# Loads asked for at other times in a graph transformer layer, and four additions on another engine

### What does this kernel compute?

```
def gat_conv(x, src, dst, W, att_src, att_dst, bias, heads, out_ch):
    h = (x @ W).reshape(N, heads, out_ch)
    a_src = jnp.einsum('nhc,hc->nh', h, att_src)
    a_dst = jnp.einsum('nhc,hc->nh', h, att_dst)
    e = jax.nn.leaky_relu(a_src[src] + a_dst[dst], NEG_SLOPE)
    ...
    alpha = ex / (s[dst] + 1e-16)
    out = jax.ops.segment_sum(h[src] * alpha[:, :, None], dst, num_segments=N)
    return out.reshape(N, heads * out_ch) + bias
...
xn = layernorm(x)
x = x + log_softmax(gat2(relu(gat1(xn)))) + mix(xn)
x = x + ffn(layernorm(x))
```

### What was edited?

In the projection, the x of the pair after next is asked for between the two stores of h1 of a pair, where before the x of the next pair was asked for ahead of them; and the transposes of the edge lists stand behind the first product. In layer 1, the rows of a pair of heads are asked for behind the shift rows of that pair, a pair later than before, and the first of these shift rows wait for all weights of head 0. In layer 2, the bias of the graph network is loaded ahead of the ten tiles of `f.mix`, the FFN's two biases have a semaphore of their own, which VectorE doesn't wait for, and GpSimd does four of the ten additions; the other six stand between the passes that add the bias.

```diff
+            def next_x(u):
+                for i in range(2):
+                    t = 2 * u + i
+                    sp.wait_ge(xn_ready, t - 1)
+                    by_rows(sp, x_loaded, xs[i][:, :], x[t * R:(t + 1) * R, :])
+
+            next_x(1)
             for u in range(U):
-                if u + 1 < U:
-                    for i in range(2):
-                        t = 2 * u + 2 + i
-                        sp.wait_ge(xn_ready, t - 1)
-                        by_rows(sp, x_loaded, xs[i][:, :], x[t * R:(t + 1) * R, :])
                 for i in range(2):
+                    if i == 1 and u + 2 < U:
+                        next_x(u + 2)
                     t = 2 * u + i
                     sp.wait_ge(h1_out, 2 * t + 2)
...
             turn(0)
             turn(1)
-            pe.wait_ge(edges_float, 1)
-            for j in range(2):
-                for r in range(ROWS):
-                    last = pe.transpose(p_cnt[j][0:R, 128 * r:128 * r + RW[r]], rowf[0:RW[r], j, r, :], ident[0:RW[r], 0:RW[r]])
-                last.then_inc(edges_T, 1)
             for slot in range(SEGS * U):
...
+                if slot == 0:
+                    turn_edges()
...
             if first:
-                by_rows(sp, h1_loaded, haug[:, 1, :, :].rearrange("p t w -> p (t w)"), h1_dram[1].rearrange("r t w -> r (t w)"))
                 for u in range(1, PAIRS):
                     sp.wait_ge(exponents_ready, (2 * u - 1) * T)
+                    if u == 1:
+                        sp.wait_ge(weights, T)
                     load(2 * u, 0)
-                    if u + 1 < PAIRS:
-                        sp.wait_ge(h1_loaded, 32 * u)
-                        if u + 2 == PAIRS:
-                            sp.wait_ge(last_heads, 16)
-                        by_rows(sp, h1_loaded, haug[:, u + 1, :, :].rearrange("p t w -> p (t w)"), h1_dram[u + 1].rearrange("r t w -> r (t w)"))
+                    if u > 1:
+                        sp.wait_ge(h1_loaded, 32 * (u - 1))
+                    else:
+                        sp.wait_ge(last_heads, 16)
+                    by_rows(sp, h1_loaded, haug[:, u, :, :].rearrange("p t w -> p (t w)"), h1_dram[u].rearrange("r t w -> r (t w)"))
                     sp.wait_ge(exponents_ready, 2 * u * T)
                     load(2 * u + 1, 1)
...
+                sp.dma_start(f.gnn_bias[:, :], gnn_bias[None, :].to_broadcast([R, s.D])).then_inc(bias_loaded, 16)
                 for t in range(T):
                     by_rows(sp, last_loaded, f.mix[:, t, :], mix_dram[t * R:(t + 1) * R, :])
-                sp.dma_start(f.gnn_bias[:, :], gnn_bias[None, :].to_broadcast([R, s.D])).then_inc(last_loaded, 16)
...
-                dve.wait_ge(last_loaded, 32 * T + 48)
+                def add(d):
+                    dve.wait_ge(biased, d + 1)
+                    return dve.tensor_tensor(f.mix[:, d, part], f.mix[:, d, part], f.x1[:, d, part], ALU.add)
+
+                dve.wait_ge(bias_loaded, 16)
+                dve.wait_ge(last_loaded, 32 * T)
                 for d in range(T):
                     dve.wait_ge(sums_out, H * T + d + 1)
-                    last = dve.tensor_tensor_reduce(out=f.x1[:, d, part], in0=f.x1[:, d, part], in1=f.gnn_bias[:, part], scale=1.0,
-                                                    scalar=-3.0e38, op0=ALU.add, op1=ALU.max, accum_out=f.peaks[:, 0, d:d + 1])
-                done(last)
+                    dve.tensor_tensor_reduce(out=f.x1[:, d, part], in0=f.x1[:, d, part], in1=f.gnn_bias[:, part], scale=1.0,
+                                             scalar=-3.0e38, op0=ALU.add, op1=ALU.max, accum_out=f.peaks[:, 0, d:d + 1]).then_inc(biased, 1)
+                    if d - 1 > BY_POOL[-1]:
+                        add(d - 1)
+                done(add(T - 1))
                 for d in range(T):
-                    last = dve.tensor_tensor(f.mix[:, d, part], f.mix[:, d, part], f.x1[:, d, part], ALU.add)
-                done(last)
-                for d in range(T):
+                    if d in BY_POOL:
+                        dve.wait_ge(mixed, d + 1)
                     last = dve.bn_stats(f.stat[:, d, 0, :], f.mix[:, d, part])
...
+            if ffn:
+                part = slice(0, f.early)
+                pool.wait_ge(last_loaded, 32 * T)
+                for d in BY_POOL:
+                    pool.wait_ge(biased, d + 1)
+                    pool.tensor_tensor(f.mix[:, d, part], f.mix[:, d, part], f.x1[:, d, part], ALU.add).then_inc(mixed, 1)
```

More of the change, by code:

```diff
@@ L631, in counts, with turn_edges @@
                 last.then_inc(used, 1)
+            def turn_edges():
+                pe.wait_ge(edges_float, 1)
+                for j in range(2):
+                    for r in range(ROWS):
+                        last = pe.transpose(p_cnt[j][0:R, 128 * r:128 * r + RW[r]], rowf[0:RW[r], j, r, :], ident[0:RW[r], 0:RW[r]])
+                    last.then_inc(edges_T, 1)
             def columns():
@@ L1268, in gat_sums @@
                 "ffn_weights_turned", "ffn_weights_out", "x_plus_mix_loaded", "late_rows_done", "late_rows_out", "late_rows_stored"))
+            bias_loaded, ffn_loaded, biased, mixed = (sem(n) for n in ("gnn_bias_loaded", "ffn_biases_loaded", "x1_biased", "mix_added"))
+            BY_POOL = range(4)
             s.sems.begin_at(16, rows_loaded[0])
@@ L1304, in _ @@
                         load(2 * u + i, i)
+                sp.dma_start(f.gnn_bias[:, :], gnn_bias[None, :].to_broadcast([R, s.D])).then_inc(bias_loaded, 16)
                 for t in range(T):
                     by_rows(sp, last_loaded, f.mix[:, t, :], mix_dram[t * R:(t + 1) * R, :])
-                sp.dma_start(f.gnn_bias[:, :], gnn_bias[None, :].to_broadcast([R, s.D])).then_inc(last_loaded, 16)
-                sp.dma_start(f.b2b[:, :], ffn_b2[None, :].to_broadcast([R, s.D])).then_inc(last_loaded, 16)
+                sp.dma_start(f.b2b[:, :], ffn_b2[None, :].to_broadcast([R, s.D])).then_inc(ffn_loaded, 16)
                 with nc.allow_non_contiguous_dma(reason="one short vector, once"):
-                    sp.dma_start(f.b1c[:, :], ffn_b1.rearrange("(f p) -> p f", p=128)).then_inc(last_loaded, 16)
-                sp.wait_ge(last_loaded, 32 * T + 48)
+                    sp.dma_start(f.b1c[:, :], ffn_b1.rearrange("(f p) -> p f", p=128)).then_inc(ffn_loaded, 16)
+                sp.wait_ge(last_loaded, 32 * T)
+                sp.wait_ge(ffn_loaded, 32)
         @block.vector
```

### Where does the old version spend its time?

How to read it: one execution, slowest core, us unless ns; L and a number is a source line. 1 busy time by engine, 2 the same in 40 slices (tenths; PEclk the granted TensorE clock), 3 DMA queues, 4 the chain that set the end, 5 groups by cost and what they waited for, 6 DMA issues and landing times. The chain is left out here.

```text
span 1062.1 us, 17828 instructions
## 1 busy us (share of the span) xinstructions
PE 997.3 (94%) x6739; PEld 753.9 (71%) x6739; DVE 842.6 (79%) x1198; ACT 484.7 (46%) x782; POOL 245.6 (23%) x331
## 2 busy tenths in 40 slices
PE   5999899998999999968999998999978999999697
PEld 4756566655566666658999998544438999999463
DVE  4539688703579997688999992699999999999845
ACT  1212212224466566845767674211105666676170
POOL 3010202001334786441111110011001121111033
PEclk9999999999999999989999999899997999999889
DMA  7210201006244200369999992655528999996003
GB/s 248 80 40 21 72 27 59 20 20 225 92 141 119 83 25 32 125 130 248 234 240 200 220 203 71 196 140 140 115 95 210 213 205 197 192 259 148 0 1 96
DMA packets 44268, 137.61 MB, mean 130 GB/s; under 512 B 7185, under 2 KB 12737, under 8 KB 41402
## 3 DMA queue, kind: packets, MB, share of 16 engines
q0 software_dynamic: 15728, 62.56, 29.2%
q1 hardware_dynamic: 25684, 68.73, 20.8%
q10 hardware_dynamic: 2794, 5.50, 1.5%
HBM read 65.77 MB, written 19.81 MB: 81 GB/s over the span
## 5 line engine op out<-in xcount | busy, mean ns | idle before, releaser
L1464 PE MATMUL p_sums<-h,work 125*125 x1400 | 159.8, 277 | 4.2 <-ACT work L1418 4.2
L1464 PEld LDWEIGHTS p_sums<-h,work 125*125 125x125 f32 x1400 | 158.5, 190 | 4.5 <-issue 4.5
L1464 PE MATMUL p_sums<-h,counts_then_work 125*125 x1400 | 157.3, 274 | 1.6 <-ACT counts_then_work L1418 1.6
L1464 PEld LDWEIGHTS p_sums<-h,counts_then_work 125*125 125x125 f32 x1400 | 155.9, 188 | 1.8 <-issue 1.8
L973 ACT ACTIVATE relu_scores<-p_scores 125x500 f32<-125x500 f32 x200 | 102.9, 594 | 78.3 <-PE p_scores L1122 78.3
L1418 ACT ACTIVATE counts_then_work<-counts_then_work,a_src_times_slope 125x1250 f32<-125x1250 f32 x80 | 106.6, 1336 | 68.4 <-DMA counts_then_work<-weights_then_logs 40.1
L1418 ACT ACTIVATE work<-work,a_src_times_slope 125x1250 f32<-125x1250 f32 x79 | 103.6, 1334 | 53.0 <-DVE work L1328 27.5
L1323 DVE SCALAR_TENSOR_TENSOR counts_then_work<-weights_then_shift_rows,a_src_times_rest 128x1250 f32<-128x1250 f32 x80 | 118.5, 1511 | 4.0 <-PE p_sums L1464 3.7
L1323 DVE SCALAR_TENSOR_TENSOR work<-weights_then_shift_rows,a_src_times_rest 128x1250 f32<-128x1250 f32 x76 | 112.8, 1515 | 4.0 <-PEq L802 3.1
L1136 PE MATMUL p_heads<-relu_scores,v 125*64 125x250 f32 x800 | 95.4, 380 | 0.0
L1032 DVE CUSTOM_DVE_ANT_0 weights_then_logs<-weights_then_logs 125x1250 bf16<-125x1250 f32 x40 | 63.7, 1592 | 24.3 <-ACT weights_then_logs L955 20.9
(11 more groups left out here) (305 smaller groups left out, 1445.9 us busy)
## 6 DMA issues: line engine op xcount, KB each, us to landing
counts_then_work<-weights_then_logs POOLq DMA_DIRECT2D x48, 625.0 KB, 8.5
weights_then_shift_rows<-shift_rows SPq DMA_DIRECT2D x16, 1250.0 KB, 7.1
work<-weights_then_logs POOLq DMA_DIRECT2D x31, 625.0 KB, 8.6
weights_then_logs<-a_src_rows SPq DMA_DIRECT2D x8, 625.0 KB, 14.7
h_rows<-weights_then_logs SPq DMA_DIRECT2D x10, 451.5 KB
counts_then_work<-a_src_rows SPq DMA_DIRECT2D x7, 625.0 KB, 3.9
h<-h_rows SPq DMA_DIRECT2D x3, 1128.8 KB
weights_x<-in_L_mix_w_qkv ACTq DMA_DIRECT2D x3, 1024.0 KB, 17.2
```

Source lines behind the costliest of these rows:

```text
L1464: last = pe.matmul(p_o[i][d // PB][0:R, d % PB * OW:(d % PB + 1) * OW], p[j][0:R, d * R:(d + 1) * R], values, start=j == 0 and d % PB == 0 ...
```

### What were the times without the change?

| | before |
|---|---|
| device time, median of 3 | 1061.29 us (1059.99 to 1064.46) |
| profiled execution: time, span | 1063.88 us, 1062.1 us |
| TensorE busy | 997.3 us, 94% |
| VectorE busy | 842.6 us, 79% |
| ScalarE busy | 484.7 us, 46% |
| GpSimd busy | 245.6 us, 23% |
| mean granted TensorE clock | 0.972 |
| DMA | 137.61 MB, mean 130 GB/s |

### What was expected?

The prediction took TensorE to set the pace of all three stages, apart from a late hand-over after the last head. Terms 3.5 + 0.5 + 2 + 3.6 = 9.6 us, shaded to 9, from 1061.3: 1052.3 us, range 1047.5 to 1058.5.

### Did it help?

Change in run time: -1.3%.

The changed kernel takes 1048.12 us (median of 4 runs, 1046.55 to 1049.80) against 1061.96 us of the kernel before beside it: 13.8 us less, ratio 0.9869, 95% interval 0.9841 to 0.9897.

What follows compares the result with a forecast made beforehand.

Steps and rivals of the forecast that it cites:

- The term for it: Projection: with x asked for two pairs ahead, TensorE's waits for one-hot tiles shrink; 3.5 us credited of 4.6.
- Edges behind the first product: Start of the projection: turning the edges later fills a short wait but needs the first weights earlier; 0.5 us credited.
- the term called least certain: Layer 1's start: one of three loads competing with the accumulating DMAs leaves; 2 us credited of TensorE's 7.6 us waits.
- The feared wait of VectorE for the shift rows of head 2: Layer 1: rows landing some 6 us late, with projection waits staying, would give 1063.7 us; slower overall: chance 0.05.
- The failed step: After the last head: moving four of ten additions to GpSimd takes 2.2 of 5.44 us off VectorE.
- the 3.6 us credited to the last head: After the last head: 2.46 us bias wait plus 2.2 us additions, 4.6 us, cut to about 3.6 us.

### Why was the prediction right, and where its terms were off?

The kernel became 13.8 us faster, 1061.96 to 1048.12 us (ratio 0.9869, 0.9841 to 0.9897); 1052.3 was forecast, with a range of 1047.5 to 1058.5. The direction held, and the time lies in the range, 0.6 us above its lower edge. One step failed, on GpSimd's additions, and its term came out 2.5 us too large; the terms of the projection and of layer 1 were about half of what came, so the errors cancel in part.

**The main cause is the x asked for earlier in the projection.** With it alone the kernel took 1055.52 us, 6.8 us less (ratio 0.9936, 0.9913 to 0.9959), about half of the whole. The stretch from the store of the first pair's row of scores to the first reload of such rows took 181.4 to 183.2 us in five traces with the old order and 174.5 in all three with the new one. Before, SyncE's program asked for the third pair's x behind the store of that row, at 67.35 us, while VectorE had been ready for its statistics since about 60 us: it sat idle 11.45 us until the x came, 19.0 us with the two later pairs, then had no one-hot tiles ready, and TensorE waited. In the changed kernel that x is asked for at 34.95 us, and none of these waits is left.

**The term for it was too small: 3.5 us were credited of four waits of TensorE for one-hot tiles, 4.6 us in all, since one might be of another origin; it is 7.1 us in the trace.** All four waits went with the x, so no discount was due. And behind the longest of them, 2.37 us, TensorE ran at a lowered clock: it was granted 1.00 ahead of the wait and 0.50, the lower of its two levels, for some 3.5 us behind it. All five traces with this wait have such a stretch there, some 3.5 us in three and over 6 us in two; the three without the wait have none. The same 854 instructions were busy for 173.35 us before and 170.83 after, 2.5 us that no list of waits shows. The forecast priced a wait at its own length only.

**Edges behind the first product, 0.5 us:** a short wait at the start was to be filled. TensorE's wait for VectorE's edge lists, 1.0 to 2.0 us in four traces with the old order, is gone in the four with the new one, which wait 0.7 us for the transposed x instead. The first row is stored at 65.74 to 66.67 us in these, 66.33 to 67.38 in the others, medians 0.8 us apart in ranges that overlap. With this part alone the kernel took 1061.63 us (ratio 0.9962, 0.9930 to 0.9994). The term fits, but neither fixes its size.

**Layer 1, 2 us, the term called least certain:** loads of head-pair rows were to delay the accumulating DMAs, and so ScalarE's exponentials, for which TensorE waits. The mechanism was right. ScalarE can use the first accumulating DMA 5.2 us after its issue in place of 8.5 once SyncE's loads are out of its way, and the layer takes 187.4 to 188.5 us in four traces with the change, 190.6 to 195.5 in four without; by medians 4.0 us. The term was taken from TensorE's waits for `work` tiles, 7.6 us, of which 4.2 lie at the start of layer 2 and stayed. It left out 3.8 us of waits for the other exponentials (`counts_then_work`) in layer 1. In that layer both kinds together are 6.8 to 8.3 us without the change and 3.1 to 3.7 with it. By time alone it isn't settled: with this part alone 1059.19 us, ratio 0.9976 (0.9947 to 1.0006). The feared wait of VectorE for the shift rows of head 2, now asked for later, didn't come: asked for at 479.65, they were there when VectorE went on to head 2 at 490.59.

**The failed step: four of ten additions moved to GpSimd were to take 2.2 us off VectorE behind the last head.** They put 1.5 us on. Beside GpSimd's additions (5.82 us for four, 1.46 each) VectorE's passes, which add the bias, start every 1.48 us where they start every 0.55 alone: four passes lose 3.7 us, more than the 2.2 saved. So from its first pass to the last totals VectorE takes 17.9 us in three traces with additions on GpSimd and 16.3 to 16.5 in five without, one of them the changed kernel with all ten additions given back to VectorE. The Trainium skill, page "SBUF — State Buffer", section "SBUF: two separate sides", says that a VectorE operation with two inputs in SBUF and a GpSimd operation that reads SBUF exclude each other for the whole instruction; the trace agrees, since the pass reads two such tiles and its interval is that of an addition. An addition on GpSimd with VectorE idle is in no run, so what the additions themselves lose isn't shown. So of the 3.6 us credited to the last head only about 1.1 is seen: VectorE's last totals come 4.4 us after TensorE's end in the four traces without this part and 3.3 in the three with additions on GpSimd (medians), thanks to the 2.46 us wait for the FFN bias that went. With the last head's part alone the kernel took 1060.06 us (0.9971, 0.9947 to 0.9995), an interval that holds 1.1 and 3.6 us alike.

The sum by traces is 7.1 + 0.8 + 4.0 + 1.1 = 13.0 us of the 13.8 measured. That it comes so close is in part luck, since stretches that no part touches differ by up to 3.2 us between executions. With only the x put back in the changed kernel it took 1053.94 us, 4.0 us more by the ratios and 5.8 by the medians, though the projection was 8.7 us longer in its trace, which is of the slowest of its ten runs. Those spread over 10 us; how long the lowered clock lasted in the ones without a trace stays open.

### What carries over to other kernels?

In a queue that works in order, look for a load that stands behind a store or a wait of another stage: the engine that idles for it may be one ahead of the bottleneck, and show as that one's lateness. Price a wait of TensorE above its length, by comparing the busy time of the same instructions in stretches with and without it. Before work is moved from VectorE to GpSimd, see what VectorE does beside it: if both read SBUF at the same time, the move can cost more than it takes away.

### What did the runs show of the hardware that was not expected?

Behind a wait of about 2.4 us the granted clock fell in all five traces that have it: 1.00 before the wait, then 0.50 for over 6 us in two and some 3.5 us in three, though TensorE was busy again; eight products of the values then took 6.5 and 4.8 to 5.0 us in place of 3.68. And the FFN, which no part touches, took 53.59 and 52.23 us in two executions, each with a second stretch at a granted 0.50 in it, and 50.2 in six, so one pair of spans (1062.1 and 1045.4 us) overstated the change by 2.9 us against the medians.
